# Layer 0's stores of x1 move from ScalarE's queue to SyncE's in a two-layer graph kernel

## What was changed

In layer 0, ScalarE no longer issues the store of `x1`. SP issues it at the end of its own step, for the group seven steps back, after a wait for that group's `x1`. SP's loop is three steps longer.

```diff
@@ load_layer0 (SP) @@
                     need(sp, S["x1_rdy"], n - 3)
                     sp.dma_start(xb[:, slot, :, :], rows4(x, n)).then_inc(S[f"xl_in{slot}"], 16)
+                n = grp(i, u, 7)
+                if n:
+                    n, slot, r = n
+
+                    sp.wait_ge(S["x1_rdy"], n + 1)
+                    sp.dma_start(runs4(x1_dram, n), flat(x1[:, slot, :, :])).then_inc(S[f"x1_out{slot}"], 16)
 
             sp.wait_ge(S["n_h"], GROUPS)
-            rounds(sp, load_layer0, 4)
+            rounds(sp, load_layer0, 7)
@@ layer0_step (ScalarE) @@
                     A(sd[:, slot, :], mv[:, slot, :, 1], ACT.Sqrt, bias=eps_t[:, :]).then_inc(S["l_sd"], 1)
-                    act.wait_ge(S["x1_rdy"], n + 1)
-                    act.dma_start(runs4(x1_dram, n), flat(x1[:, slot, :, :])).then_inc(S[f"x1_out{slot}"], 16)
```

## What the kernel has to compute

```python
def gnn0(nodes, edges, senders, receivers, ...):
    transf = nodes @ W_node + b_node
    edg = edges @ W_edge + b_edge
    norm = rsqrt(sender_degree)[senders] * rsqrt(receiver_degree)[receivers]
    msgs = norm[:, None] * relu(transf[senders] + edg)
    agg = segment_sum(msgs, receivers, n) + relu(transf + root_emb) / receiver_degree[:, None]
    return relu(agg)

def gnn1(h, weight, bias, src, dst):
    agg = segment_sum((h * norm)[src], dst, n) * norm
    out = concatenate([h, agg], axis=1) @ weight + bias
    return out / sqrt(sum(out * out, axis=1))

h = relu(layernorm(x));  x = x + gnn0(h, edge_attr, src, dst, ...)     # 50000 x 128, f32
h = relu(layernorm(x));  x = x + gnn1(h, weight, bias, src, dst)
```

## Baseline

| | |
|---|---|
| median of 3 runs | 1366.17 us (1365.7 to 1370.87) |
| the profiled execution | 1368.84 us, its span 1367.0 us |
| busy: PE, DVE, ACT, POOL | 88%, 84%, 72%, 74% |
| layer 0 in the trace | from 310.8 us (first gather) to about 840 us |
| 500 to 600 us, within layer 0: PE, DVE, ACT, POOL busy | 90.42, 95.52, 87.11, 76.22 us of 100 |
| 500 to 600 us: DMA | mean busy share 1.01, 325 GB/s |

### Its profile

The page is one execution under the profiler, slowest core; times in us unless marked ns, Lnnn a source line. Parts: engine busy times, 40 slices in busy tenths (PEclk is TensorE's granted clock), DMA queues, the critical chain, the costliest instruction groups (busy, mean ns, idle before and its releaser), DMA issues.

```text
span 1367.0 us, 35309 instructions
## 1 busy us (share of the span) xinstructions
PE 1198.3 (88%) x8474; PEld 978.6 (72%) x8474; DVE 1147.2 (84%) x4535; ACT 990.4 (72%) x3437; POOL 1012.7 (74%) x1327
## 2 busy tenths in 40 slices
PE   6895999994989889898889981799999999999997
PEld 3444777772767666666667761799988998989996
DVE  8997676777799999999988995588888888888887
ACT  6883777660688888888878784477777777777776
POOL 4875999987777777777777762777777777777771
PEclk9997999995999999999999995999999999999999
DMA  4003989963999999999999994255555555555553
GB/s 133 1 1 110 290 282 287 283 206 106 279 299 311 323 325 324 321 328 321 318 307 301 300 309 156 55 160 154 157 160 162 160 158 159 154 161 147 160 161 105
DMA packets 267868, 288.28 MB, mean 211 GB/s; under 512 B 27227, under 2 KB 179654, under 8 KB 267658
## 3 DMA queue, kind: packets, MB, share of 16 engines
q1 hardware_dynamic: 148490, 131.12, 32.0%
q10 hardware_dynamic: 94080, 102.99, 21.4%
q0 software_dynamic: 25088, 51.63, 15.1%
HBM read 182.66 MB, written 102.96 MB: 209 GB/s over the span
## 4 chain that ended last, share of the span: by engine, by line
PE 33%; DVE 23%; POOL 20%; issue 13%; DMA 6%; ACT 4%; DVEq 1%; ACTq 0%; SPq 0%; POOLq 0%
PE bank L1121 15%; PE bank L1077 12%; POOL h L647 8%; POOL ring L621 6%; POOL gath L621 5%; DVE v L930 4%; DVE gath L287 4%; DMA ring<-table,src_use 3%; DVE pick L876 3%; DVE low_hot L281 2%; DMA gath<-table,src_use 2%; PE bank L1199 2%; PE bank L1201 2%; DVE bnst L953 2%; DVE x L944 2%
## 5 line engine op out<-in xcount | busy, mean ns | idle before, releaser
L1121 PEld LDWEIGHTS bank<-ring,pick 128*128 128x128 f32 x3344 | 399.1, 194 | 153.8 <-issue 152.4
L1121 PE MATMUL bank<-ring,pick 128*128 x3344 | 425.5, 281 | 75.6 <-DMA ring<-table,src_use 27.5
L621 POOL DMA_INDIRECT ring<-table,src_use x392 | 374.4, 955 | 150.6 <-issue 140.2
L621 POOL DMA_INDIRECT gath<-table,src_use x392 | 383.4, 978 | 129.1 <-issue 120.9
L876 DVE TENSOR_TENSOR pick<-bank,rel 128x512 f32<-128x512 f32 x418 | 267.8, 685 | 112.6 <-PE bank L1121 88.7
L1347 ACT ACTIVATE agg<-bank,scales 128x128 f32<-128x128 f32 x392 | 112.1, 369 | 137.5 <-PE bank L1121 137.5
L647 POOL TENSOR_SCALAR h<-xb,rs,nb 128x128 f32<-128x128 f32 x392 | 173.8, 467 | 15.8 <-DVE nb L777 15.5
L1287 ACT ACTIVATE q<-ya,scales 128x128 f32<-128x128 f32 x392 | 125.3, 390 | 75.6 <-DVE scales L910 66.6
L1319 ACT ACTIVATE h<-x,bi,sc 128x128 f32<-128x128 f32 x392 | 161.3, 493 | 0.6 <-ACT h L1319 0.5
L1077 PE MATMUL bank<-w,hT 128*128 128x128 f32 x784 | 156.7, 282 | 4.9 <-DVE x L966 3.4
L1077 PE MATMUL bank<-w,aT 128*128 128x128 f32 x784 | 151.6, 275 | 0.0
(11 more groups left out here) (134 smaller groups left out, 2072.6 us busy)
## 6 DMA issues: line engine op xcount, KB each, us to landing
xb<-in_x SPq DMA_DIRECT2D x196, 256.0 KB, 4.8
table<-ya ACTq DMA_DIRECT2D x98, 258.0 KB, 4.3
ya<-table SPq DMA_DIRECT2D x98, 258.0 KB
edge<-in_edgeT SPq DMA_DIRECT2D x98, 256.0 KB
x_dram<-x ACTq DMA_DIRECT2D x98, 256.0 KB
table<-h ACTq DMA_DIRECT2D x98, 256.0 KB
xb<-x_dram SPq DMA_DIRECT2D x98, 256.0 KB
out<-x ACTq DMA_DIRECT2D x98, 256.0 KB
```

Source lines behind the costliest of these rows:

```text
L621: pool.indirect_dma_start(out=dst, out_offset=None, in_=table, in_offset=bass.IndirectOffsetOnAxis(ap=col, axis=0)).then_inc(landed, 16)
L1121: return mm(sums_out(layer, par, j), pick[:, par, k * T + j, :], ring_flat[:, k * w:][:, bass.ds(place[j], w)], start=k == 0 and j % in_ba ...
```

## On the chip

Change in run time: +1.5%.

| | before | after |
|---|---|---|
| median | 1365.93 us (1365.64 to 1370.87, 4 runs) | 1386.08 us (1382.89 to 1386.76, 4 runs) |
| ratio | | 1.0147, 95% interval 1.0132 to 1.0162 |
| span of the profiled execution | 1367.0 us | 1384.2 us |
| first and last `x1` of layer 0 begin at | 351.0 and 835.5 us | 349.8 and 853.8 us |
| so one `x1` every (97 steps) | 4.995 us | 5.196 us |

What follows compares the result with a forecast made beforehand. The prediction took GpSimd's unbroken gathers to bound layer 0, at 5.0 us a group. ScalarE's saving lay hidden beside q and SP had time, so the terms summed to 0: 1365.5 us, between 1359 and 1371.

Steps and rivals of the forecast that it cites:

- ScalarE itself gains next to nothing: Layer 0, ScalarE: the store's 0.33 us issue, 98 times, 32 us in all, lies in q's shadow; gain next to nothing.
- The path of the engines does not set the end, GpSimd's gathers do: Layer 0: GpSimd's 386 unbroken gathers, 5.0 us a group, make 481 of 493 us; a faster ScalarE starts none earlier.
- The bytes are the same; the store shares a queue with three loads; the sum is 0: Layer 0, SP's queue: same bytes, store beside three loads; 0 on the path, perhaps 1 us either way by gather lengths.
- The later edge load: SP's step in layer 0: the new wait for x1 sends the next edge load some 2 us later, nearly four steps in hand.
- The strongest way to be slower: loads behind the store land late, TensorE and VectorE stall, GpSimd meets its limit of seven groups: Layer 0: late loads make GpSimd wait about 0.1 us a step, some 10 us, giving 1376 us; slower had chance 0.08.

Runs made afterwards that it cites:

- SP's added wait alone: Kernel before, ScalarE still issuing the store; SP only waits for the x1 of seven steps back at its step's end: 1366.11 us, ratio 1.0017.

## Review

### Why the prediction was wrong

The forecast was no change, 1365.5 us with a range of 1359 to 1371 and a chance of 0.08 for slower; the kernel took 1386.08 us, 1.47% more than before.

**The main cause.** The moved store goes out right behind `x1`, 0.9 us before VectorE's sequencer loads one word of `wide` into a register, and the load's median between 400 and 800 us rises from 305 to 654 ns. The pick, VectorE's compare that TensorE's sums need, can't begin until that word is there, and VectorE's typical step, the median time from one `x1` to the next, grows by as much, from 4.76 to 5.12 us. 349 ns on 97 steps would be 34 us. Some of it is covered, because before the change the gathers already held the pace at 4.995 us a step; 20 us come out, with one `x1` every 5.196 us. It is the store of `x1`: in steps in which ScalarE's other store, that of `h`, went out less than 0.5 us or more than 4 us before the load, the load took 299 to 319 ns before the change (64 loads) and a median of 616 ns after it (25 loads). Two runs show that the time is lost by this load. With the load moved ahead in VectorE's step and SP's store left as changed, the kernel took 1363.04 us, against 1363.23 us for the same move without the change. With the load left in place and SP's store issued 2.6 us before the next scales, it took 1366.29 us and the load 307 ns, against 1364.04 us for the kernel before.

**"ScalarE itself gains next to nothing": borne out.** The issue's 0.33 us lay in the shadow of q, which ScalarE computes meanwhile: its four parts take 1.28 us with the issue among them and 1.28 us without it. With the store on SP at a harmless moment the kernel was no faster than before (1366.29 against 1364.04 us).

**"The path of the engines does not set the end, GpSimd's gathers do": true of the kernel before, and the step that failed.** The gathers' 5.0 us a group were read as a bound that leaves the other engines free. VectorE's typical step was 4.76 us long (4.71 and 4.72 us in two steps, from the `x1` at 603.88 us to those at 608.59 and 613.31), so the room was about 0.24 us a step. The prediction neither worked out this room nor priced a delay on VectorE; the delay was 0.35 us. After the change the last gather still begins at 808.0 us, earlier than before (812.4), while the last `x1` begins 18 us later: the gathers had stopped being the end.

**"The bytes are the same; the store shares a queue with three loads; the sum is 0": the missing term.** The sum counted ScalarE's issue, SP's time and the gathers. It put at nothing what the store does, at its new moment, to an instruction that is no transfer: VectorE's register load, whose median grew by 349 ns. The later edge load, which was counted, was harmless, as forecast: with SP's added wait alone it went out 0.93 us before VectorE's load in place of 2.09, some 1.2 us later, and the kernel took 1366.11 us. And the queue was harmless: with the store standing on SP's queue in front of two loads, at the later moment, the time was 1366.29 us. Both are some 2 us above the 1364.04 us of the kernel before, a tenth of what the change cost. On queues the Trainium skill ("DMA: Bandwidth & Descriptors", "Issuing engines are not separate DMA queues") says that transfers run on the same DMA engines whichever engine issues them, and that spreading the issue over engines saves only sequencer time. The run with the store on SP's queue at the later moment agrees, with 1366.29 us against 1364.04.

**"The strongest way to be slower: loads behind the store land late, TensorE and VectorE stall, GpSimd meets its limit of seven groups": the wrong mechanism.** The slower side was given 1376 us by late loads. TensorE's waits for gathers fell out of the costliest rows after the change, and GpSimd waited for ScalarE's messages for 1.2 us between 318 and 810 us, as little as before (1.8). The stall of VectorE was there, but by the register load.

**How it could have been seen.** The trace of the kernel before held it: the register load's maximum was 1002 ns beside a median of 305, and the pick stood right behind it, with 15.9 us of idle time in front of picks between 400 and 800 us. The long loads went with a store: the seven that had the store of `h` 0.8 to 1.1 us before them took 531 to 1002 ns, against 299 to 319 ns where it went out less than 0.5 us or more than 4 us before. The profile leads away from it in two ways: a register load is a sequencer's instruction and so counts neither as busy nor among the costliest groups, and the idle time behind it is put down to TensorE (31.3 of 39.9 us after), since the wait in front of the pick names the sum's semaphore. That the scales, which wait for the same sum, had gone before shows that it was not TensorE.

**What stays open.** Why a store lengthens a register load is not shown. The store of `h` on ScalarE, which after the change lies a median of 0.68 us before the load (0.29 us before the change), lengthens it as well when it is 0.8 to 1.1 us ahead; its share of the 20 us was not measured. TensorE's own register load, of `ring_at`, became longer too, from 332 to 665 ns, and was not moved by itself; with VectorE's load moved ahead and the store as changed it still took a median of 426 ns, and no time was lost. A run with VectorE's load done twice delayed the pick by a median of 0.83 us, lengthened the typical step by 0.82 us and took 1427.03 us, so delay in front of the pick is paid in full in VectorE's step. How much of it the gathers then cover was not worked out: the mean step after the change, 5.196 us, is 0.08 us above the typical one, and the longer steps were not followed. Nor were the 2 us by which the kernels with SP's added wait alone and with the store at the later moment lie above the kernel before.

### What to carry to other kernels

Before a transfer is moved to another moment, look at what the sequencers do in the microsecond or two behind that moment, above all register loads whose word the next instruction needs; they are in the trace by their own line, not among the busy groups. Load such words early in the step, beside work that doesn't need them: this made the kernel indifferent to the moved store. Where one engine's pace is called the bound, work out how much room the next one has per step, since a quarter of a microsecond in a step of five was all there was here.

### What was not expected of the hardware

A register load of one word from SBUF took 299 to 305 ns when nothing disturbed it, and a median of 654 ns with a store of 256 KB issued about 0.9 us ahead of it; with the store and no edge load in the 1.7 us before it, 724 ns. TensorE's load of `ring_at`, at the same place in the step, went from 332 to 665 ns. An edge load of the same size issued 0.93 us ahead left VectorE's load at 305 ns. The same is seen in the trace of the kernel before, where the store came from ScalarE. Of VectorE's and TensorE's register loads between 400 and 800 us for which the store of `h` was the only transfer that SP or ScalarE issued in the 2.6 us before them, five at 0.2 to 0.6 us behind it took 306 to 315 ns, twelve at 0.8 to 1.6 us took 469 to 745 ns, and two at 1.9 us took 329 and 333 ns. The Trainium skill ("DMA: Bandwidth & Descriptors", "Latency and other measured facts") gives a floor of about 600 ns for a `tensor_load`. The trace does not agree: its shortest are 299 ns, and 600 ns is nearer to the disturbed ones.
